# A two-layer graph network: layer 2's gathered rows in two buffers by ring parity, indices staged two rings ahead

**Profiler page.** The page is one execution under the profiler, slowest core; times in us unless marked ns, Lnnn a source line. Parts: engine busy times, 40 slices in busy tenths (PEclk is TensorE's granted clock), DMA queues, the critical chain, the costliest instruction groups (busy, mean ns, idle before and its releaser), DMA issues.

```text
span 733.2 us, 20615 instructions
## 1 busy us (share of the span) xinstructions
PE 616.9 (84%) x5045; PEld 492.7 (67%) x5045; DVE 578.9 (79%) x1863; ACT 269.6 (37%) x624; POOL 507.7 (69%) x582
## 2 busy tenths in 40 slices
PE   3369999999986089989989999989999999999872
PEld 1239999999984056767767777757766767777661
DVE  8999999999858986787767787767777777777656
ACT  1567777777725731211212222122211221221113
POOL 2047777777786576777777777777777777777752
PEclk9979999999998589999999999999999999999995
DMA  6052223222310332222222223222222222322213
GB/s 169 10 171 74 79 75 80 76 78 77 80 42 0 95 78 63 67 67 71 71 69 69 68 74 73 65 73 72 72 68 68 67 69 68 70 70 66 68 28 88
DMA packets 37681, 52.97 MB, mean 72 GB/s; under 512 B 10565, under 2 KB 25558, under 8 KB 37606
## 3 DMA queue, kind: packets, MB, share of 16 engines
q0 software_dynamic: 17504, 35.88, 20.1%
q1 hardware_dynamic: 16352, 13.88, 6.2%
q10 hardware_dynamic: 3750, 2.44, 1.4%
HBM read 46.56 MB, written 5.60 MB: 71 GB/s over the span
## 4 chain that ended last, share of the span: by engine, by line
POOL 34%; DVE 23%; issue 22%; PE 10%; DMA 5%; DVEq 2%; ACT 1%; ACTq 1%; POOLq 0%; SPq 0%
POOL keys_room L627 31%; DVE keys_room L1256 6%; PE misc L1012 4%; DMA keys_room<-x_dram,idx 4%; DVE oh_src L1255 3%; POOL late L534 3%; DVE sum L1277 2%; PE ring_ps L1056 2%; DVE Y L1277 2%; DVE stats L1400 1%; DVEq L1277 1%; PE z_ps L1070 1%; PE z_ps L905 1%; PE misc L1119 1%; ACTq L380 1%
## 5 line engine op out<-in xcount | busy, mean ns | idle before, releaser
L627 POOL DMA_INDIRECT keys_room<-x_dram,idx x355 | 338.6, 954 | 118.1 <-issue 108.7
L1012 PE MATMUL misc<-Xparts,sum 128*128 128x384 bf16 x1300 | 236.6, 335 | 7.0 <-DVE keys_room L1427 6.9
L1418 DVE TENSOR_TENSOR sum<-misc,node_id 128x3200 bf16<-128x3200 f32 x53 | 184.7, 3485 | 14.5 <-PE misc L1000 13.4
L1012 PEld LDWEIGHTS misc<-Xparts,sum 128*128 128x128 bf16 x1300 | 130.2, 102 | 86.8 <-DVE keys_room L1427 9.7
L809 ACT COPY late<-ring_ps 128x384 f32<-128x384 f32 x104 | 49.8, 479 | 288.5 <-PE ring_ps L1056 282.1
L905 PE MATMUL z_ps<-room,Xparts 128*128 128x216 bf16 x1200 | 150.0, 256 | 2.3 <-DVE Y L1277 2.3
L534 POOL DMA_INDIRECT late<-xs_dram,idx x128 | 123.0, 961 | 40.0 <-issue 37.5
L1056 PE MATMUL ring_ps<-room,keys_room 128*128 128x96 f32 x816 | 118.5, 279 | 29.4 <-DMA keys_room<-x_dram,idx 29.0
L1056 PEld LDWEIGHTS ring_ps<-room,keys_room 128*128 128x128 f32 x816 | 108.9, 193 | 42.2 <-DMA keys_room<-x_dram,idx 36.0
L724 ACT CAST room<-ring_ps 128x300 bf16<-128x300 f32 x288 | 114.6, 412 | 35.1 <-PE ring_ps L896 23.2
L905 PEld LDWEIGHTS z_ps<-room,Xparts 128*128 128x128 bf16 x1200 | 111.4, 97 | 12.5 <-DVE Y L1277 4.4
(11 more groups left out here) (193 smaller groups left out, 468.4 us busy)
## 6 DMA issues: line engine op xcount, KB each, us to landing
G_rows<-x_dram SPq DMA_DIRECT2D x544, 0.5 KB
G_rows<-x_dram ACTq DMA_DIRECT2D x480, 0.5 KB
keys_room<-x_dram,idx POOLq DMA_INDIRECT x355
types<-in_edge_type_dram SPq DMA_DIRECT2D x28, 192.0 KB
late<-xs_dram,idx POOLq DMA_INDIRECT x128
types<-in_edge_type_dram SPq DMA_DIRECT2D x27, 64.0 KB
x_dram<-Xs SPq DMA_DIRECT2D x6, 256.0 KB
out_dram<-Y SPq DMA_DIRECT2D x12, 128.0 KB
```

The source lines that it names most:

```text
L627: g.indirect_dma_start(G[:, q, :], None, x1_dram[:, :], bass.IndirectOffsetOnAxis(ap=idx[:, b, j:j + 1], axis=0)).then_inc(s_g[q], 16)
L1012: last = t.matmul(misc[0][:, 0:3 * D], oh_pick[:, n, h, :], Xparts[:, h, :, :].rearrange("p c f -> p (c f)"), start=(h == 0), stop=(h == H ...
L1418: v.tensor_tensor(oh_pick[:, n, :, :], misc[1][:, n * P:(n + 1) * P].unsqueeze(1).to_broadcast([P, HB, P]), node_id[:, :].unsqueeze(2).to_ ...
```

**Starting point.**

| | before |
|---|---|
| median of 3 runs | 733.09 us (732.05 to 733.36) |
| profiled execution, own time | 734.99 us |
| its span in the trace | 733.2 us |
| PE busy | 616.9 us (84%) |
| DVE busy | 578.9 us (79%) |
| GpSimd (POOL) busy | 507.7 us (69%) |
| ACT busy | 269.6 us (37%) |

**Task.**

```python
def layer1(x, edge_index, edge_weight, W, b, gamma, beta):
    h = x @ W                                   # dinv from the destinations' degrees
    msg = h[src] * (dinv[src] * dinv[dst])[:, None]
    y = relu(segment_sum(msg, dst, num_segments=n) + b)
    return gamma * (y - mean(y, 0)) * rsqrt(var(y, 0) + 1e-5) + beta

def layer2(h, edge_index, etype, norm, weight, w_comp, bias):
    hsrc, coef = h[src], w_comp[etype]
    msg = sum(hsrc @ weight[b] * coef[:, b][:, None] for b in range(8)) * norm
    return relu(segment_sum(msg, dst, num_segments=n) + bias)

x = layernorm(x + layer1(x, ...))
x = layernorm(x + layer2(x, ...))
```

**Change tried.** A second buffer `G_odd` with its own 16 semaphores takes the gathered rows of odd rings, `G` those of even ones; picked tiles stay in `G`. `idx` has four parts instead of two, and ScalarE stages the indices of the ring after the next. Four parts are filled ahead of the loop, and `src_i` is one ring longer. GpSimd's loop body covers six rings instead of three. The two helpers of TensorE and ScalarE take the ring's parity, and the counts awaited per semaphore are halved.

```diff
-        src_i = sb("src_i", [P, TILES + RING], I32)
+        src_i = sb("src_i", [P, TILES + 2 * RING], I32)
+        G_odd = sb("G_odd", [P, RING, D], F32)
-        idx = sb("idx", [P, 2, HALF], I32)
+        idx = sb("idx", [P, 4, HALF], I32)
+        s_g_odd = [sem(f"s_g_odd{i}") for i in range(RING)]
...
-            def gather_ring(w, i, left_out):
+            def gather_ring(w, i, odd, left_out):
+                rows, landed = (G_odd, s_g_odd) if odd else (G, s_g)
                 for b in range(2):
                     pool.wait_ge(s_stage1, w * (TILES // HALF) + i * 2 + (b + 1))
...
-                        g.indirect_dma_start(G[:, q, :], None, x1_dram[:, :],
-                                             bass.IndirectOffsetOnAxis(ap=idx[:, b, j:j + 1], axis=0)
-                                             ).then_inc(s_g[q], 16)
+                        g.indirect_dma_start(rows[:, q, :], None, x1_dram[:, :],
+                                             bass.IndirectOffsetOnAxis(ap=idx[:, 2 * odd + b, j:j + 1], axis=0)
+                                             ).then_inc(landed[q], 16)
...
-                gather_ring(w, 0, RING)
-                with pool.Fori(0, GANGS) as gang:
-                    for u in range(GANG):
-                        gather_ring(w, gang * GANG + (u + 1), ROW_TILE if u == GANG - 1 else RING)
-                gather_ring(w, RINGS - 1, EXTRA)
+                gather_ring(w, 0, 0, RING)
+                with pool.Fori(0, GANGS // 2) as two:
+                    for u in range(2 * GANG):
+                        gather_ring(w, two * (2 * GANG) + (u + 1), (u + 1) % 2,
+                                    ROW_TILE if u % GANG == GANG - 1 else RING)
+                gather_ring(w, RINGS - 1, 1, EXTRA)
...
-            for b in range(2):
+            for b in range(4):
                 a.copy(idx[:, b, :], src_i[:, b * HALF:(b + 1) * HALF]).then_inc(s_stage1, 1)
...
-                        t0 = i * RING + (RING + (q // 2) * HALF)
-                        a.copy(idx[:, q // 2, :], src_i[:, bass.ds(t0, HALF)]).then_inc(s_stage1, 1)
+                        t0 = i * RING + (2 * RING + (q // 2) * HALF)
+                        a.copy(idx[:, 2 * odd + q // 2, :], src_i[:, bass.ds(t0, HALF)]).then_inc(s_stage1, 1)
...
-            def tiles_of(w, i, quads, beside=False, plain=None, gang=None, buf=0, before_last=False,
+            def tiles_of(w, i, odd, nth, quads, beside=False, plain=None, gang=None, buf=0, before_last=False,
                          last_ring=False):
+                rows, landed = (G_odd, s_g_odd) if odd else (G, s_g)
...
-                        source = G[:, j, :]
+                        source = rows[:, j, :]
                         if j in PICKS:
+                            source = G[:, j, :]
...
-                            pe.wait_ge(s_g[j], (w * RINGS + i) * 16 + 16)
+                            pe.wait_ge(landed[j], (w * (RINGS // 2) + nth) * 16 + 16)
```

More of the change, by code:

```diff
@@ L91, in gnn_kernel @@
     assert GANG * GANGS + 2 == RINGS and ROW_TILE // QUAD == NQ - 1 and ROW_TILE not in PICKS
+    assert GANG == 3 and RINGS % 2 == 0 and PLAIN % 2 == 0
     assert ACT_CHUNKS == (NQ + 1) * GANG and GANGS % 4 == 0
@@ L674, in _ @@
             act.wait_ge(s_tr, 4)
-            a.copy(src_i[:, TILES:TILES + RING], ring_ps[1][:, 0:RING]).then_inc(s_edges, 1)
+            a.copy(src_i[:, TILES:TILES + 2 * RING], ring_ps[1][:, 0:2 * RING]).then_inc(s_edges, 1)
             a.copy(src_i[:, 0:TILES], ring_ps[1][:, 0:TILES]).then_inc(s_edges, 1)
@@ L801, in row_chunk, with sums_out @@
                 fetch_rows(act, mybir.EngineType.Activation, gang, buf, sum(SP_CHUNKS) + n)
-            def sums_out(w, i, gang=None, buf=0, u=0):
+            def sums_out(w, i, odd, gang=None, buf=0, u=0):
                 for q in range(NQ):
@@ L832, in _ @@
                             row_chunk(g, buf, u * (NQ + 1))
-                            sums_out(w, g * GANG + u, g, buf, u)
-                sums_out(w, RINGS - 2)
+                            sums_out(w, g * GANG + u, (buf * GANG + u) % 2, g, buf, u)
+                sums_out(w, RINGS - 2, 0)
                 type_one_hots(w * RINGS + RINGS)
-                sums_out(w, RINGS - 1)
+                sums_out(w, RINGS - 1, 1)
             normalise(1, Y, s_outr)
@@ L1044, in tiles_of @@
                             pe.wait_ge(s_extraout, w + 1)
+                            source = G[:, j, :]
                         elif j == EXTRA:
-                            pe.wait_ge(s_g[j], (w * (RINGS - 1) + i) * 16 + 16)
+                            pe.wait_ge(landed[j], (w * (RINGS // 2 - odd) + nth) * 16 + 16)
                         elif j != ROW_TILE:
-                            pe.wait_ge(s_g[j], (w * RINGS + i) * 16 + 16)
+                            pe.wait_ge(landed[j], (w * (RINGS // 2) + nth) * 16 + 16)
                         elif gang is None:
-                            pe.wait_ge(s_g[j], (w * PLAIN + plain) * 16 + 16)
+                            pe.wait_ge(landed[j], (w * (PLAIN // 2) + plain) * 16 + 16)
                         else:
@@ L1087, in _ @@
                 coefs(w * RINGS + 1)
-                tiles_of(w, 0, first)
+                tiles_of(w, 0, 0, 0, first)
                 sources(1, w * RINGS * 2 + 4)
                 whole_pick(w, 0, 1)
-                tiles_of(w, 0, second, plain=0)
+                tiles_of(w, 0, 0, 0, second, plain=0)
                 whole_pick(w, 1, 0)
@@ L1101, in gang_of_rings @@
                         i = g * GANG + (u + 1)
+                        m = buf * GANG + u + 1
+                        odd, nth = m % 2, two * GANG + m // 2
                         if u < GANG - 1:
-                            tiles_of(w, i, whole, beside=True, plain=g * (GANG - 1) + (u + 1))
+                            tiles_of(w, i, odd, nth, whole, beside=True, plain=two * 2 + (m // 4 if odd else m // 2))
                         else:
-                            tiles_of(w, i, whole, beside=True, gang=two, buf=buf, before_last=before_last)
+                            tiles_of(w, i, odd, nth, whole, beside=True, gang=two, buf=buf, before_last=before_last)
                         if u < GANG - 1 or not before_last:
@@ L1115, in _ @@
                     gang_of_rings(GANGS // 2 - 1, buf, before_last=(buf == 1))
-                tiles_of(w, RINGS - 1, first)
+                tiles_of(w, RINGS - 1, 1, RINGS // 2 - 1, first)
                 pe.wait_ge(s_ohextra, w + 1)
@@ L1123, in _ @@
                 through_bases(w, RINGS - 1, RINGS - 1, first, 0)
-                tiles_of(w, RINGS - 1, second, plain=PLAIN - 1, last_ring=True)
+                tiles_of(w, RINGS - 1, 1, RINGS // 2 - 1, second, plain=PLAIN // 2 - 1, last_ring=True)
                 through_bases(w, RINGS - 1, RINGS - 1, second, 1)
```

**After the run.** The kernel now needs 0.72% less time.

The changed kernel takes 726.68 us (median of 6 runs, 725.43 to 727.29) against 732.57 us for the kernel before in the same comparison (6 runs, 729.65 to 733.36): the ratio is 0.9928, with a 95% interval of 0.9909 to 0.9948. Timed again beside the kernel before later on, it took 726.39 us against 731.97 us, ratio 0.992 (0.9893 to 0.9947).

The account below looks back on a forecast made before the run. The prediction took GpSimd's gathers in layer 2 to bound the kernel. Waits of 1.47 + 3.57 + 1.1 = 6.1 us would go, less 0.3 us for added work, giving 727.3 us, in 725.3 to 730.3.

Parts of the forecast that it names:

- GpSimd bounds the loop: Layer 2: GpSimd's 355 gathers, one issued every 1.25 us, set the pace; TensorE waits, idle 29.0 us for gathered rows.
- The two waits of the start: Before the first gathers of rings 1 and 2: waits 1.47 and 3.57 us beyond the usual 0.30 would go.
- The later waits: Later in layer 2's loop: nine waits for indices total 3.8 us, 2.7 of it usual gaps, so 1.1 to be won.
- The allowance of 0.3 us: Two more index copies on ScalarE before layer 2's loop and GpSimd's doubled loop body: 0.3 us taken off the gain.
- The opposite case of the forecast: Layer 2's 355 gathers: 0.03 us more on each is 10.7 us, time about 738 us; slower by over 0.2%: chance 0.04.
- TensorE would easily take the 6.1 us up: TensorE, behind GpSimd after the start, has 29.0 us of idle over the loop, far more than the 6.1 to catch up.

**Why the prediction was right.**

Forecast were 727.3 us, 5.8 below the 733.09 known then; measured were 726.68 us, 5.9 below the kernel before in the same comparison (ratio 0.9928, 0.9909 to 0.9948), and 5.6 below when both were timed again.

**Main cause.** In layer 2 GpSimd issues 355 gathers, one every 1.25 us, and everything else fits beside them. With one buffer a gather of a ring (16 tiles of edges) had to wait until TensorE had read the ring before and ScalarE had staged new indices, and GpSimd stood still for those waits. With two buffers it does not: its idle time before the gathers fell from 118.1 to 111.9 us, and the gathers' stretch, from the first start to the last, from 451.81 to 444.39 us. With every old wait put back and both buffers kept, the waits returned, the stretch was 447.41 us again and the kernel took 729.61 us. Two executions with equal gathers (947 ns) and the same fall of TensorE's clock near 275 us differ by 6.1 us in the stretch, and the four waits above 0.4 us of the one with a single buffer exceed the usual gaps by just 6.1 us.

**GpSimd bounds the loop: right, and shown.** Nine more microseconds of work on GpSimd between two rings made the kernel 10 to 11 us slower, and none of it was absorbed: the gathers' stretch grew by those 9 us and by the 2.2 us that the gathers themselves took longer in that execution.

**The two waits of the start, 1.47 and 3.57 us: the right waits, one of them sized by one execution.** Both are gone in the changed kernel, where rings 1 and 2 follow with the usual gap of 0.30 us. (The forecast let both rings wait for ring 0 alone; ring 1 needs not even that, since its indices are filled ahead.) But the wait of 3.87 us at ring 2 is not a constant of the kernel before. In the execution that the forecast rested on, TensorE's granted clock stood at 0.50 (1.2 GHz) from 276 to 278 us and 25 matmuls took 5.91 us; in another profile of the same kernel the clock stayed at 1.00 (2.4 GHz), they took 4.23 us and the wait was 1.78 us. The term is then 1.48 instead of 3.57, and all waits together 3.3 instead of 6.1 us. So that the forecast of 5.8 us came out to 0.1 us is in part luck. The kernel before took 728.9 to 734.9 us over its 56 runs on several chips, with medians of 730.0 to 732.6 us by comparison, the changed one 725.4 to 727.6 us over 12; the medians of all are 731.2 and 726.7 us, and 4.5 us would be the gain by them. The changed kernel met the same fall of the clock in one of its two profiles (25 matmuls in 5.71 us), and GpSimd did not wait for it. That this is why its times spread less is likely, but was not tested by itself.

**The later waits, 1.1 us: right.** No gather waits for indices after 340 us. Here too the size goes with the execution: above 0.4 us the kernel before has two such waits in one profile, together 1.0 us over the usual gaps, and one in the other, 0.45 us over.

**The allowance of 0.3 us for two more index copies and the longer loop body: not needed.** The first gather starts at 251.01 us, at 250.99 before, and no gap of the steady 0.30 us grew at a turn of the loop. The opposite case of the forecast, gathers slower by 0.03 us each, did not come.

**That TensorE would easily take the 6.1 us up: the outcome was right, the reason too easy.** Its 29.0 us of idle time over the whole loop are not at hand at the start. Undisturbed, TensorE needs 16.3 us for a ring (tile matmuls of the changed kernel's rings 1, 2 and 3 begin at 286.15, 302.44 and 318.75 us), and GpSimd 17.5 or, where one gather is left out, 16.25. The lag closes by about 0.8 us a ring, so the lead is needed for several rings behind the start: with only rings 1 and 2 let free, ring 3 waited 1.81 us. Nor is TensorE the only one to hold a half buffer back. With the old waits put back from ring 7 on, 5.0 us of the gain were lost in a single wait of 5.25 us before ring 7's first gather. TensorE had read the half by then but for 0.3 us; ScalarE staged the indices 4 us after that read, since its one-hots for that ring began after 5.25 us without arithmetic where 2.0 to 2.3 are usual. Such a pause comes every sixth ring in the kernel before as well, where ScalarE's loop begins anew; what makes it was not tested. The lead of two rings hides it, and it is needed at least up to ring 13, before which another 1.01 us was waited with rings 3 to 25 held back.

**What stays open.** With two buffers but every old wait in place the kernel was still 0.27% faster than the one before (729.61 against 730.85 us, ratio 0.9973, 0.9951 to 0.9994). The traces show nothing for it: its stretch is 447.41 us with 2.8 us of waits, the kernel before's second profile has 447.93 with 3.3. It may be a different share of executions in which the clock falls, or of the 278 to 283 us outside the gathers' stretch; neither was tested.

One thing makes the gathers' rows readable. The Trainium skill, Perfetto Trace Analysis, section DMA Instruction — SWDGE (GPSIMD), says that the profiler ends such an instruction when the descriptors are generated, not when the data have moved. This case's trace agrees: with every old wait put back, a gather is busy 0.94 us and its data land 2.6 us (median) after issue, when one or two further gathers have been issued.

```profile
DMA to landing us min/median/max: 2.4/2.6/4.8
```

**What to carry to other kernels.**

Where one engine issues at a fixed cadence and is never idle but for a hand-back of its buffer, read the gap before each of its instructions: the gaps beyond the usual one are what a second buffer can win, here 6.1 of 118.1 us of idle time. Take them from more than one execution, since a wait that hangs on another engine's speed took 1.78 us in one and 3.87 in the next. Ask how fast the reader catches up per turn (0.8 us a ring here), not how idle it is in all. And look at every engine in the chain that hands the buffer back: here the reader was nearly on time at ring 7, and the engine that stages the indices was 4 us late.

**What the runs showed that was not expected.**

- TensorE's granted clock fell to 0.50 near 276 us in three of nine profiles and not in the others, with the same instructions ahead of it. From 270 to 274 us TensorE, waiting for gathered rows, was busy 2.43 us (kernel before), 2.34 us (rings 7 to 25 held back) and 2.25 us (changed kernel, second profile) where it fell, and 3.44 us (kernel before, second profile) and 2.69 us (changed kernel) where it did not. The cost was 1.5 to 1.7 us on 25 matmuls. What decides it was not tested.
- The median gather took 944 ns in six of the nine profiles, 947 ns in two (one with one buffer, one with two) and 952 ns in one, for the same instruction: it goes with the execution or the chip and not with the buffers. Over 355 gathers, 3 ns are 1.1 us.
- With GpSimd stopped for 9.35 us, TensorE's clock fell to a mean of 0.74 from 380 to 395 us, and the loop was no slower for it than by the stop itself.
- ScalarE pauses for 4.7 to 5.4 us instead of 2.0 to 2.3 before the one-hots of rings 6, 12 and 18, in the kernel before and in the changed one, and the index copy of that ring's first half comes about 4 us after the read that allows it (ring 6 with rings 7 to 25 held back), 0.4 us at the ring before. With a lead of one ring that can stop GpSimd; with a lead of two no gather waited for it.
